# An audio tower on one core: ScalarE scales the normalised heads, GpSimd adds their bias and forms both quantisation scales, and the slots are laid anew

## The chip, the cores and the metric

The kernel runs on one core of a Trainium2 chip. The core has five engines that run side by side, each through its own instructions in order: PE (TensorE, the matrix unit), DVE (VectorE), ACT (ScalarE), POOL (GpSimd) and SP (SyncE, which here only starts DMAs). They wait for each other through semaphores. PE writes its results to PSUM, which DVE and ACT read and POOL does not. The metric is the device time of one execution in microseconds (us). The kernel before takes 1665.57 us (median of 3 runs, 1665.23 to 1668.41).

## The reference

For each of 32 sequences `x` of 128 channels by 375 times:

```
a   = (ewma(x) + ewma(x reversed) reversed) / 2        # alpha 0.1, along the 375 times
h   = a.T @ W.T + b                                     # 375 tokens of 256
n   = layernorm(h)
q, k, v = bitlinear(n, wq/wk/wv)                        # 16 query heads, 8 key heads of 16
o   = softmax(q k^T / 4) v                              # two query heads share a key head
u   = layernorm(o) * ln_g + ln_b                        # the step that is moved
h   = h + bitlinear(u, wo)
f   = layernorm(h)
h   = h + bit(silu(bit(f, w_gate)) * bit(f, w_up), w_down)
bitlinear(x, w): r = rmsnorm(x); s = 127 / max|r| of a row
                 (round(r * s) / s) @ ternary(w).T + bias
```

`bitlinear` and `bit` round rows to whole numbers in -127..127 and weights to -1, 0, 1 times a step. So a row needs a factor (to round with) and a scale (to undo it after the matmul).

## The kernel before, in words

The tokens of a sequence are three tiles of 125 partitions. Attention runs as a pipeline over sequences: iteration `it` of the loop works on five of them at once, each in another stage. EMBED (`it`+3) scans `x`, makes and rounds the tokens. PROJECT (`it`+2) makes q, k, v and splits them into three bf16 parts. MAXIMA (`it`+1) multiplies queries with keys only to take each row's maximum. SCORES (`it`) multiplies again with the maxima subtracted, takes the exponential on ACT and weighs the values on PE. OUTPUT (`it`-1) normalises the heads and rounds them, and CLOSE (`it`-2) projects them and adds them to the tokens (`resid`). From `it` = -3 to -1 and from 31 to 33 only some stages are live.

An iteration has 12 steps (`STEPS`). In step n PE does, in this order, slot 2n, a matmul for a maximum, two for scores, a maximum, two for scores, slot 2n+1, a maximum, the weighing of step n-1, a maximum (L434, L451, L467 of the code before). The maxima go through two PSUM banks (`maxima_ps`): PE may write a third only when DVE has reduced the first (L673). The scores too have two halves: PE writes the next only when ACT has taken the exponential (L519) of the one a step earlier.

Everything else on PE goes through one more PSUM bank, `work_ps`, in numbered slots. The table `USES` says which slot holds which work: the transpose of the rounded tokens (`x01`), q, k, v (`qkv0` to `qkv2`), transposes of keys and queries (`kT`, `q0T`, `q1T`), of the maxima (`shift0`, `shift1`), of the heads (`back0` to `back2`), of the rounded heads (`a01`), the token matmuls (`tok0` to `tok2`) and the output projection (`wo01`, `wo2`). A slot is written only when the one before it has been emptied, by DVE for `tok`, `back` and `wo`, by ACT for the rest. PE takes its instructions in order, so a slot that is not yet free holds the maxima behind it too.

Small work on ACT and DVE hangs on steps in two tables named `extras`: ACT's key (n, k) stands behind exponential k of step n, DVE's key (n, u) behind maximum u. POOL has no steps, only an order (its `iteration`), and waits for what it needs.

The work around the change, before: DVE takes the turned heads out of `work_ps` and divides (`take_heads`, L711 and L713), ACT centres and squares them (L563, L568), POOL multiplies by `ln_g` (`multiply_norm`, L999) and raises the variance to -0.5 (`gain_of_norm`, L1004, L1006), and DVE does `attn * gain + ln_b` in one instruction for each tile (`scale_heads`, L769). Then ACT squares again, DVE takes the largest (`largest_head`, L732) and makes the factor, the product `top` and the scale in three instructions (`scale_factors`, L743, L745, L748, once for the heads and once for the tokens), and POOL rounds (L1020 for heads, L992 for tokens). The semaphores `a_scaled` and `h_scaled` tell of all three.

After the last iteration the second half begins: a feed-forward pipeline over 32 sequences (gate and up matmuls L1207, silu L1268, product L1330, rounding L1393, down L1225). It uses the same PSUM banks and the buffers of attention.

## Time and profile before

| what | us |
|---|---|
| median of the runs | 1665.57 |
| the profiled execution's own time | 1666.93 |
| its span, first to last instruction | 1665.0 |
| PE, DVE, ACT, POOL busy | 1511.6, 1471.5, 1329.0, 1106.2 |
| attention with all stages live | from about 210 to 1210 |
| feed-forward | from about 1293 to the end |

The profiled execution took 1.4 us more than the median. Busy means that an instruction of the engine was running. A busy PE is not a PE at its peak, since matmuls are pipelined and their ends are modelled; PEld, the weight load, shows better when PE has to wait, because each matmul's load is the first thing that does.

### The profile page before, as it was taken

The numbers are of one execution on the slowest core, as the hardware profiler recorded it, in microseconds if no ns is written. First come the engines' busy times: TensorE is split into PE (matmuls) and PEld (weight loads), VectorE is DVE, ScalarE is ACT, GpSimd is POOL, SyncE is SP. The second block draws the span as 40 slices with busy tenths as digits, with TensorE's granted clock in tenths as the row PEclk, the third lists the DMA queues.
The fourth block names the chain that finished last, engine by engine and source line by source line (L and its number), as shares of the span: only waits on it lengthen the run. The fifth ranks groups of instructions, "written<-read, shape, count | busy, mean of one in ns | idle before, by whom it ended". The sixth has DMA issues, their size and how long they took to land.

```text
span 1665.0 us, 38542 instructions
## 1 busy us (share of the span) xinstructions
PE 1511.6 (91%) x10468; PEld 849.1 (51%) x10468; DVE 1471.5 (88%) x3626; ACT 1329.0 (80%) x2597; POOL 1106.2 (66%) x1838
## 2 busy tenths in 40 slices
PE   2689999999999999999999999999996889988996
PEld 1244555555555545555455555555542566666664
DVE  4778999999999999999999999999874899999995
ACT  2357888888888888888888888888877788888885
POOL 1555666666666666666666666666635789888985
PEclk9999999999999999999999999999998999999998
DMA  3433433333333333333334333333311011111111
GB/s 121 140 90 105 110 98 91 104 104 96 103 103 103 102 89 104 101 99 103 101 99 108 89 98 98 108 99 100 102 50 40 20 32 33 37 37 30 34 37 38
DMA packets 115024, 139.69 MB, mean 84 GB/s; under 512 B 8581, under 2 KB 101349, under 8 KB 114466
## 3 DMA queue, kind: packets, MB, share of 16 engines
q1 hardware_dynamic: 113378, 134.43, 29.1%
q10 hardware_dynamic: 1600, 4.72, 0.8%
q8 instruction: 20, 0.33, 0.1%
q14 instruction: 26, 0.21, 0.0%
HBM read 68.81 MB, written 70.31 MB: 84 GB/s over the span
## 4 chain that ended last, share of the span: by engine, by line
PE 35%; POOL 20%; DVE 17%; issue 12%; ACT 11%; DMA 2%; POOLq 1%; DVEq 0%; SPq 0%; ACTq 0%
PE maxima_ps L434 9%; PE heads_ps L467 7%; DVE maxima L673 7%; PE scores_ps L451 5%; ACT probs L519 4%; PE scores_ps L1207 4%; PE work_ps L365 3%; POOL qkv_tokens L1443 3%; POOL resid L1029 3%; POOL probs L1393 2%; PE work_ps L374 2%; DVE resid L725 2%; PE work_ps L1225 2%; DVE attn L769 2%; ACT square_junk L568 2%
## 5 line engine op out<-in xcount | busy, mean ns | idle before, releaser
L673 DVE TENSOR_REDUCE maxima<-maxima_ps 125x1 f32<-125x375 f32 x1536 | 792.1, 541 | 54.9 <-PE maxima_ps L434 48.0
L519 ACT ACTIVATE probs<-scores_ps 125x750 f32<-125x750 f32 x768 | 594.8, 791 | 55.6 <-PE scores_ps L451 52.9
L434 PE MATMUL maxima_ps<-stacks 96*125 96x375 bf16 x1536 | 545.9, 359 | 41.6 <-DVE maxima L673 26.6
L434 PEld LDWEIGHTS maxima_ps<-stacks 96*125 96x125 bf16 x1536 | 207.1, 135 | 430.8 <-DVE maxima L673 293.5
L451 PE MATMUL scores_ps<-stacks 99*125 99x375 bf16 x1536 | 376.1, 326 | 5.7 <-issue 3.1
L467 PE MATMUL heads_ps<-probs,values 125*32 125x375 f32 x3072 | 322.8, 492 | 0.4 <-ACT heads_sb L526 0.3
L451 PEld LDWEIGHTS scores_ps<-stacks 99*125 99x125 bf16 x1536 | 206.5, 137 | 37.4 <-ACT probs L519 9.9
L999 POOL TENSOR_TENSOR attn<-attn,w_vec 125x256 f32<-125x256 f32 x96 | 69.8, 727 | 150.1 <-ACT square_junk L568 150.1
L1330 DVE SCALAR_TENSOR_TENSOR stacks<-scores_ps,f_gate_up_scale,probs 125x512 f32<-125x512 f32 x192 | 136.0, 747 | 12.1 <-ACT probs L1268 10.5
L1268 ACT ACTIVATE probs<-scores_ps,f_gate_up_scale 125x512 f32<-125x512 f32 x192 | 131.5, 685 | 14.4 <-PE scores_ps L1207 10.6
L1393 POOL TENSOR_SCALAR probs<-stacks,f_product_small 125x1024 f32<-125x1024 f32 x96 | 107.2, 1116 | 21.7 <-DVE f_product_small L1347 14.0
L1338 DVE TENSOR_REDUCE f_product_amax<-stacks 125x1 f32<-125x1024 f32 x96 | 116.2, 1211 | 2.2
L1225 PE MATMUL work_ps<-stacks,parts 128*125 128x256 bf16 x768 | 102.2, 276 | 17.5 <-ACT parts L1275 17.5
L1275 ACT ACTIVATE parts<-maxima_ps 128x1000 bf16<-128x1000 int16 x96 | 96.1, 1001 | 15.2 <-PE maxima_ps L1216 15.2
L545 ACT ACTIVATE qkv_tokens<-work_ps,token_scale 125x512 f32<-125x512 f32 x96 | 66.0, 688 | 51.1 <-PE work_ps L384 26.2
L1225 PEld LDWEIGHTS work_ps<-stacks,parts 128*125 128x125 bf16 x768 | 84.6, 137 | 37.6 <-ACT parts L1275 32.5
L467 PEld LDWEIGHTS heads_ps<-probs,values 125*32 125x32 f32 x3072 | 60.6, 108 | 83.8 <-issue 60.6
L975 POOL TENSOR_TENSOR parts<-channels,parts 128x375 bf16<-128x375 f32 x96 | 85.7, 893 | 18.3 <-POOL parts L973 18.1
L1207 PE MATMUL scores_ps<-stacks,x_ints_t 128*125 128x512 bf16 x384 | 96.4, 388 | 1.7 <-DVE stacks L1330 0.9
L971 POOL TENSOR_TENSOR channels<-channels,parts 128x375 f32<-128x375 f32 x96 | 85.5, 890 | 17.6 <-POOL parts L969 17.6
L1207 PE MATMUL scores_ps<-stacks 128*125 128x512 bf16 x384 | 93.9, 380 | 0.1
L1020 POOL TENSOR_SCALAR attn<-attn,a_small 125x256 f32<-125x256 f32 x96 | 44.5, 479 | 67.2 <-DVE a_small L745 67.2
(128 smaller groups left out, 2667.2 us busy)
## 6 DMA issues: line engine op xcount, KB each, us to landing
stacks<-q_scratch SPq DMA_DIRECT2D x64, 562.5 KB, 4.7
q_scratch<-parts SPq DMA_DIRECT2D x64, 281.2 KB, 3.2
stacks<-k_scratch SPq DMA_DIRECT2D x64, 281.2 KB, 5.2
q_scratch<-parts SPq DMA_DIRECT2D x64, 187.5 KB, 3.8
out<-qkv_tokens SPq DMA_DIRECT2D x32, 375.0 KB
k_scratch<-parts SPq DMA_DIRECT2D x32, 281.2 KB, 3.2
x_sb<-x SPq DMA_DIRECT2D x32, 187.5 KB, 4.7
k_scratch<-parts SPq DMA_DIRECT2D x32, 187.5 KB, 3.8
```

The source lines that it names most:

```text
L434: nc.tensor.matmul(maxima_ps[0:P, u % 2, 0:T], q_stack[parity][0:ROWS, head, tile_cols(t)], k_stack[parity][0:ROWS, head // 2, :], start=T ...
L451: last = nc.tensor.matmul(scores_ps[0:P, k, g, 0:T], k_stack[parity][:, 2 * q + k, tile_cols(t)], q_stack[parity][:, 4 * q + 2 * k + g, :] ...
L467: last = nc.tensor.matmul(heads_ps[32 * i:32 * (i + 1), 0:T], values[parity][:, t, 2 * q + i // 2, :], probs[:, t, i, :], start=(t == 0), ...
L519: nc.scalar.activation(probs[:, n % TILES, 2 * k:2 * k + 2, :], scores_ps[0:P, k, :, 0:T], ACT.Exp, scale=float(D) ** -0.5).then_inc(probs ...
L673: nc.vector.tensor_reduce(maxima[:, t, head:head + 1], maxima_ps[0:P, u % 2, 0:T], axis=AX.X, op=ALU.max)\
L1207: last = nc.tensor.matmul(gate_up_ps[0:P, c, which, :], x_ints_t[parity][:, half, tile_cols(t)], gu[:, half, c0:c0 + CHUNK], start=(half = ...
L1225: last = nc.tensor.matmul(down_ps[0:P, 0:E], product_t[:, j, :], down_w[:, j, :], start=(j == 0), stop=(j == NJ - 1))
L1268: nc.scalar.activation(silu[:, c, :], gate_up_ps[0:P, c, 0, :], ACT.Silu, scale=gate_up_scale[parity][:, 0, t:t + 1]).then_inc(silu_ready, 1)
L1275: nc.scalar.activation(product_t[:, :, :], turned_ps[:, buffer, :, 0:P].bitcast(INT16), ACT.Copy).then_inc(copied, 1)
L1330: nc.vector.scalar_tensor_tensor(out=product[:, t, CHUNK * c:CHUNK * (c + 1)], in0=gate_up_ps[0:P, c, 1, :], scalar=gate_up_scale[parity][ ...
L1338: nc.vector.tensor_reduce(product_amax[:, col], product[:, t, :], axis=AX.X, op=ALU.max, apply_absolute_value=True).then_inc(product_amax_ ...
L1393: ts(product_ints[:, t, :], product[:, t, :], product_small[:, 1, t:t + 1], MAGIC, ALU.mult, ALU.add)\
```

## The change

Five things change. First, `scale_heads` on DVE becomes `gain_heads` on ACT (a copy with a scale per row) and `add_norm_bias` on POOL. Second, `scale_factors` on DVE becomes `factors` (one instruction); the product and the scale are made on POOL in `scale_heads` and `scale_tokens`, behind the rounding. Third, the table of slots and both `extras` tables are laid anew, the second scan goes to step 3, and POOL's order is another. Fourth, at the start the token weights have a semaphore of their own, the other vectors come later in SP's queue, and the preparation of the weights is spread over the steps. Fifth, the first tile of the feed-forward (gate, up, product, rounding) is issued inside the last-but-one iteration.

```diff
-    (0, "x01", PROJECT),
+    (1, "x01", PROJECT),
...
-            def scale_heads(t, o):
-
-                if t == 0:
-                    dve.wait_ge(a_step, o * A_STEPS + 2)
-                dve.wait_ge(a_multiplied, o * TILES + t + 1)
-                nc.vector.scalar_tensor_tensor(out=attn[:, t, :], in0=attn[:, t, :], scalar=a_small[:, 1, t:t + 1],
-                                               in1=vec("ln_b"), op0=ALU.mult, op1=ALU.add).then_inc(a_affine, 1)
...
+            def gain_heads(t, o):
+                act.wait_ge(a_multiplied, o * TILES + t + 1)
+                if t == 0:
+                    act.wait_ge(a_step, o * A_STEPS + 2)
+                nc.scalar.activation(attn[:, t, :], attn[:, t, :], ACT.Copy, scale=a_small[:, 1, t:t + 1]).then_inc(a_gained, 1)
...
+            def add_norm_bias(t, o):
+                wait_alone(pool, a_gained, o * TILES + t + 1, passed)
+                tt(attn[:, t, :], attn[:, t, :], vec("ln_b"), ALU.add).then_inc(a_affine, 1)
...
-                nc.vector.tensor_tensor(top, gain, amax[:, :], ALU.mult).then_inc(done, 1)
-                dve.wait_ge(done, b * SCALE_STEPS + 2)
...
+            def scale_heads(o, parity):
+
+                wait_alone(pool, u_amax_ready, (o + 1) * (TILES + 1), passed)
...
+                tt(a_small[:, 5, :], a_small[:, 3, :], u_amax[:, :], ALU.mult).then_inc(a_top, 1)
+                wait_alone(pool, a_top, o + 1, passed)
...
+                ts(out_scale[parity][:, 0, :], a_small[:, 5, :], MIN_AMAX, w.step[0:P, WO:WO + 1], ALU.max, ALU.mult)\
+                    .then_inc(a_scaled, 1)
...
-                (1, 1): [(scan, 1, EMBED)],
...
+                (3, 0): [(scan, 1, EMBED)],
+                (5, 0): [(largest_head, 0, OUTPUT)],
+                (5, 2): [(largest_head, 1, OUTPUT)],
...
+                    add_norm_bias(0, o)
+                    add_norm_bias(1, o)
...
                 if live(it, PROJECT):
                     split_parts(0, c)
+                if live(it, OUTPUT):
+                    add_norm_bias(2, o)
+                if live(it, PROJECT):
+                    split_parts(1, c)
...
+                    scale_heads(o, 1 - parity)
...
-        def project_rows():
+        def project_first_tile():
             pe.wait_ge(weights_loaded, 32)
-            run(pe, iteration)
-
-        return lambda: turn_x(0), project_rows
+            for c in range(2):
+                gate_up(0, 0, c, 0)
+
+        return lambda: turn_x(0), project_first_tile, lambda: run(pe, iteration)
```

In the diff `gain_heads` stands in ACT's part, `add_norm_bias` and the new `scale_heads` in POOL's, and `scale_tokens` is the twin of `scale_heads`. The new slots are: 1 `x01`, 2 `shift1`, 3 to 5 `back0` to `back2`, 6 to 8 `qkv0` to `qkv2`, 9 `tok0`, 10 `kT`, 11 `tok1`, 12 `q0T`, 14 `tok2`, 15 `wo01`, 18 `shift0`, 20 `q1T`, 22 `wo2`, 23 `a01`. Before they were: 0 `x01`, 2 `qkv0`, 3 `shift1`, 4 `qkv1`, 5 to 7 `back0` to `back2`, 8 `tok0`, 9 `qkv2`, 10 `kT`, 11 `tok1`, 12 `q0T`, 13 `tok2`, 15 `wo01`, 16 `q1T`, 18 `shift0`, 20 `wo2`, 21 `a01`. ACT's new table: centring and squaring of the heads in steps 1 to 3, the three scalings behind the exponentials (4, 0), (4, 1) and (5, 0), the squares of the scaled heads behind (5, 0), (5, 1) and (6, 1). DVE's: the largest of the heads in (5, 0), (5, 2) and (8, 0), of the tokens in (6, 0), (7, 0) and (9, 0), the factors in (9, 1) for the tokens and (10, 1) for the heads.

On DVE, in the middle of an iteration with all stages but EMBED and PROJECT live. Before (names as above; `a_small` holds the small factors of the heads, `u_amax` their largest values):

```order
L673 TENSOR_REDUCE maxima<-maxima_ps 125x1 x5
L769 SCALAR_TENSOR_TENSOR attn<-attn,a_small,w_vec 125x256
L673 TENSOR_REDUCE maxima<-maxima_ps 125x1 x2
L769 SCALAR_TENSOR_TENSOR attn<-attn,a_small,w_vec 125x256
L673 TENSOR_REDUCE maxima<-maxima_ps 125x1 x5
L769 SCALAR_TENSOR_TENSOR attn<-attn,a_small,w_vec 125x256
L673 TENSOR_REDUCE maxima<-maxima_ps 125x1 x2
L732 TENSOR_REDUCE u_amax<-attn 125x1
```

The same place now:

```order
L694 TENSOR_REDUCE maxima<-maxima_ps 125x1 x11
L753 TENSOR_REDUCE u_amax<-attn 125x1
L694 TENSOR_REDUCE maxima<-maxima_ps 125x1 x2
L753 TENSOR_REDUCE u_amax<-attn 125x1
L694 TENSOR_REDUCE maxima<-maxima_ps 125x1 x7
```

The three scalings are gone from between the maxima, and the largest value of a tile is taken as soon as that tile is ready.

On ACT, steps 4 and 5 of an iteration with all stages live, before (L563 centres the tokens, L550 empties `kT` and `q0T`, L568 squares):

```order
L563 ACTIVATE h_centred<-resid,h_sum 125x256
L545 ACTIVATE qkv_tokens<-work_ps,token_scale 125x512
L519 ACTIVATE probs<-scores_ps 125x750
L549 REGISTER_ALU
L550 ACTIVATE channels<-work_ps,w_qk_bias,w_scale 128x375
L519 ACTIVATE probs<-scores_ps 125x750 x2
L588 REGISTER_ALU
L568 ACTIVATE square_junk,h_squares<-h_centred 125x256
L563 ISA
L563 ACTIVATE h_centred<-resid,h_sum 125x256
L550 ACTIVATE channels<-work_ps,w_qk_bias,w_scale 128x375
```

The same steps now (L607 is the new scaling):

```order
L607 ACTIVATE attn<-attn,a_small 125x256
L561 REGISTER_ALU
L562 ACTIVATE channels<-work_ps,w_qk_bias,w_scale 128x375
L531 ACTIVATE probs<-scores_ps 125x750
L607 ACTIVATE attn<-attn,a_small 125x256
L580 ACTIVATE square_junk,u_squares<-attn 125x256
L600 REGISTER_ALU
L580 ACTIVATE square_junk,h_squares<-h_centred 125x256
L531 ACTIVATE probs<-scores_ps 125x750
L575 ISA
L575 ACTIVATE h_centred<-resid,h_sum 125x256
L580 ACTIVATE square_junk,u_squares<-attn 125x256
```

Between the exponentials of step 5 there now stand three passes over a tile where none stood, and two more behind the second one.

On POOL, from the power of the variance on, before (L969 to L975 split the keys; what follows is the shift of the maxima):

```order
L1006 TENSOR_TENSOR a_small<-a_small,w_power 125x3
L999 TENSOR_TENSOR attn<-attn,w_vec 125x256
L98 REGISTER_ALU
L969 TENSOR_SCALAR parts<-channels 128x375
L98 ISA
L971 TENSOR_TENSOR channels<-channels,parts 128x375
L98 REGISTER_ALU
L973 TENSOR_SCALAR parts<-channels 128x375
L98 REGISTER_ALU
L975 TENSOR_TENSOR parts<-channels,parts 128x375
```

The same place now (L1015 adds the bias, L979 to L985 split the keys, then the queries):

```order
L1022 TENSOR_TENSOR a_small<-a_small,w_power 125x3
L1015 TENSOR_TENSOR attn<-attn,w_vec 125x256 x2
L98 REGISTER_ALU
L979 TENSOR_SCALAR parts<-channels 128x375
L98 ISA
L981 TENSOR_TENSOR channels<-channels,parts 128x375
L98 REGISTER_ALU
L983 TENSOR_SCALAR parts<-channels 128x375
L98 REGISTER_ALU
L985 TENSOR_TENSOR parts<-channels,parts 128x375
L1015 TENSOR_TENSOR attn<-attn,w_vec 125x256
L979 TENSOR_SCALAR parts<-channels 128x375
```

The third tile's bias stands behind the whole splitting of the keys; before, nothing of the heads stood between the power and the rounding on POOL except one multiplication by `ln_g`.

## Rows read from the trace of the kernel before

**Rows 1.** The page, busy us of each engine with share and count.

```profile
PE 1511.6 (91%) x10468; PEld 849.1 (51%) x10468; DVE 1471.5 (88%) x3626; ACT 1329.0 (80%) x2597; POOL 1106.2 (66%) x1838
```

**Rows 2.** Busy time by stretch: us, then busy (count) of PE, PEld, DVE, ACT, POOL.

```profile
283.16:1136.56 853.40, 827.00 (x5732) 435.02 (x5735) 801.35 (x2048) 721.90 (x1427) 558.24 (x991) 1.00 0.36 100
```

**Rows 3.** The chain that ended last, in order of time: start, us, what.

```profile
283.16 1.74 POOL resid L1029
...
1136.56 1.68 POOL resid L1029
```

**Rows 4.** Groups of instructions from 283.16 to 1136.56: columns as the page's part 5.

```profile
L673 DVE TENSOR_REDUCE maxima<-maxima_ps 125x1 f32<-125x375 f32 x1105 | 569.7, 541 | 22.1 <-PE maxima_ps L434 17.4
L519 ACT ACTIVATE probs<-scores_ps 125x750 f32<-125x750 f32 x553 | 429.2, 791 | 29.9 <-PE scores_ps L451 28.1
...
L434 PEld LDWEIGHTS maxima_ps<-stacks 96*125 96x125 bf16 x1104 | 146.8, 133 | 300.4 <-DVE maxima L673 203.4 <-issue 70.7
...
L999 POOL TENSOR_TENSOR attn<-attn,w_vec 125x256 f32<-125x256 f32 x69 | 50.2, 727 | 105.8 <-ACT square_junk L568 105.8
L545 ACT ACTIVATE qkv_tokens<-work_ps,token_scale 125x512 f32<-125x512 f32 x69 | 47.5, 689 | 33.7 <-POOL values L933 20.9 <-PE work_ps L384 12.8
L769 DVE SCALAR_TENSOR_TENSOR attn<-attn,a_small,w_vec 125x256 f32<-125x256 f32 x69 | 47.1, 682 | 11.5 <-POOL a_small L1006 11.5
...
L690 DVE TENSOR_TENSOR_SCAN backward<-w_decay,x_ends,x_sb 128x375 f32<-128x375 f32 x23 | 35.1, 1527 | 0.0
...
L563 ACT ACTIVATE attn<-attn,a_sum 125x256 f32<-125x256 f32 x69 | 34.9, 506 | 21.3 <-DVE attn L713 21.3
...
L1020 POOL TENSOR_SCALAR attn<-attn,a_small 125x256 f32<-125x256 f32 x69 | 32.0, 479 | 51.8 <-DVE a_small L745 51.8
L725 DVE SCALAR_TENSOR_TENSOR resid<-work_ps,out_scale,resid 125x256 f32 x69 | 31.4, 479 | 4.3 <-PE work_ps L411 2.8
L713 DVE SCALAR_TENSOR_TENSOR attn<-work_ps,sum_inverse 125x256 f32<-125x256 f32 x69 | 29.3, 424 | 2.4
L699 DVE SCALAR_TENSOR_TENSOR resid<-work_ps,w_vec 125x256 f32 x69 | 28.7, 416 | 1.7
...
L732 DVE TENSOR_REDUCE u_amax<-attn 125x1 f32<-125x256 f32 x69 | 28.2, 408 | 0.0
...
L687 DVE TENSOR_TENSOR_SCAN average<-w_decay,x_ends,x_sb 128x375 f32<-128x375 f32 x23 | 23.0, 998 | 0.8
...
L711 DVE RECIPROCAL sum_inverse<-work_ps 125x16 f32<-125x16 f32 x69 | 17.3, 250 | 6.1 <-PE work_ps L365 6.1
...
L748 DVE SCALAR_TENSOR_TENSOR out_scale<-a_small,w_step 125x3 f32<-125x3 f32 x23 | 3.7, 161 | 0.8
...
L745 DVE TENSOR_TENSOR a_small<-a_small,u_amax 125x3 f32<-125x3 f32 x23 | 3.5, 154 | 0.0
```

**Rows 5.** DVE in order of time: start, us of the merged row, what [idle before].

```profile
658.03 2.02 DVE L673 TENSOR_REDUCE maxima<-maxima_ps 125x1 f32<-125x375 f32 x4
659.97 1.59 DVE L690 TENSOR_TENSOR_SCAN backward<-w_decay,x_ends,x_sb 128x375 f32<-128x375 f32 x1
...
1242.28 2.05 DVE L673 TENSOR_REDUCE maxima<-maxima_ps 125x1 f32<-125x375 f32 x4 [0.52 <-PE maxima_ps L434]
1244.85 0.55 DVE L673 TENSOR_REDUCE maxima<-maxima_ps 125x1 f32<-125x375 f32 x1 [0.52 <-PE maxima_ps L434]
```

**Rows 6.** ACT in order of time, step 4 of the same iteration.

```profile
670.04 0.52 ACT L563 ACTIVATE h_centred<-resid,h_sum 125x256 f32 x1
670.44 0.70 ACT L545 ACTIVATE qkv_tokens<-work_ps,token_scale 125x512 f32<-125x512 f32 x1
```

**Rows 7.** The chain that ended last, from 0 to 135 us.

```profile
12.81 1.94 DVE sums L814 x4
...
26.38 4.39 DVE sums L814 x2
```

**Rows 8.** The same chain where the feed-forward begins.

```profile
1292.64 3.66 PE scores_ps L1207 x8
```

More of the change, by code:

```diff
@@ L66 @@
 USES = [
-    (0, "x01", PROJECT),
-    (2, "qkv0", PROJECT),
-    (3, "shift1", SCORES),
-    (4, "qkv1", PROJECT),
-    (5, "back0", OUTPUT),
-    (6, "back1", OUTPUT),
-    (7, "back2", OUTPUT),
-    (8, "tok0", EMBED),
-    (9, "qkv2", PROJECT),
+    (1, "x01", PROJECT),
+    (2, "shift1", SCORES),
+    (3, "back0", OUTPUT),
+    (4, "back1", OUTPUT),
+    (5, "back2", OUTPUT),
+    (6, "qkv0", PROJECT),
+    (7, "qkv1", PROJECT),
+    (8, "qkv2", PROJECT),
+    (9, "tok0", EMBED),
     (10, "kT", PROJECT),
@@ L475, in iteration @@
                     pe.wait_ge(constants_set, CONSTANTS)
-                    pe.wait_ge(small_sums, 4)
-                    nc.tensor.matmul(maxima_ps[:, 0, 0:4], ones, sums[:, 0:4], start=True, stop=True).then_inc(small_total, 1)
-                    pe.wait_ge(vectors_loaded, 48)
-                if isinstance(it, int) and it == -PROJECT:
-                    pe.wait_ge(small_set, 1)
+                    pe.wait_ge(tokens_loaded, 32)
                 if isinstance(it, int) and it == -MAXIMA:
@@ L483, in iteration @@
                 for n in range(STEPS):
+                    if isinstance(it, int) and it == -EMBED and n == 8:
+                        pe.wait_ge(small_sums, 4)
+                        nc.tensor.matmul(maxima_ps[:, 0, 0:4], ones, sums[:, 0:4], start=True, stop=True).then_inc(small_total, 1)
+                    if isinstance(it, int) and it == -PROJECT and n == 1:
+                        pe.wait_ge(small_set, 1)
+                    if isinstance(it, int) and it == B and n == 1:
+                        pe.wait_ge(heads_copied[QUADS - 1], B)
+                        turn_first_rows()
                     if isinstance(it, int) and it == B and n == 4:
-                        turn_first_rows()
+                        pe.wait_ge(probs_ready[STEPS // 2 - 1], B * 4)
+                        project_first_tile()
                     slot(2 * n, it)
@@ L785, in head_factors @@
                 dve.wait_ge(u_amax_ready, (o + 1) * (TILES + 1))
-                scale_factors(a_small, a_small[:, 3, :], u_amax, out_scale[parity][:, :, :], w.step[0:P, WO:WO + 1], a_scaled, o)
+                if not isinstance(o, int) or o > 0:
+                    dve.wait_ge(a_quantised, o)
+                factors(a_small, a_factored)
             def token_factors(_, d):
@@ L1041, in iteration @@
                 if live(it, MAXIMA):
+                    split_parts(2, m)
+                if live(it, OUTPUT):
+                    add_bias(o)
+                if live(it, MAXIMA):
                     scale_values(m, 1 - parity)
-                    split_parts(2, m)
+                if live(it, OUTPUT):
+                    multiply_norm((0,), o)
+                    multiply_norm((1,), o)
                 if live(it, EMBED):
@@ L1175, in finishing, with gating @@
         return (it, 0) if t == 2 else (it - 1, t + 1)
+    def gating(it, t):
+        return live(it, GATE) and not (isinstance(it, int) and it == 0 and t == 0)
     def sync(sp):
@@ L1245, in iteration @@
                     turn_product(fb, ft, parity if t != 1 else 1 - parity)
-                if t < 2 and live(it, GATE):
+                if t < 2 and gating(it, t):
                     gate_up(it, t, 0, parity)
-                if live(it, GATE):
+                if gating(it, t):
                     gate_up(it, t, 1, parity)
@@ L1302, in iteration @@
                     copy_turned(fb, ft, parity if t != 1 else 1 - parity)
-                if t < 2 and live(it, GATE):
+                if t < 2 and gating(it, t):
                     gate(it, t, 0, parity)
-                if live(it, GATE):
+                if gating(it, t):
                     gate(it, t, 1, parity)
@@ L1319, in square_rows, with gate_first_tile @@
             square((0, 1, 2), b)
-        return lambda: square_rows(0), lambda: copy_x(0, 0), lambda: square_rows(1), lambda: run(act, iteration)
+        def gate_first_tile():
+            for c in range(2):
+                gate(0, 0, c, 0)
+        return lambda: square_rows(0), lambda: copy_x(0, 0), gate_first_tile, lambda: square_rows(1), lambda: run(act, iteration)
     def vector(dve):
@@ L1379, in iteration, with multiply_first_tile @@
                     largest_row(it + NORM)
-                if live(it, GATE):
+                if gating(it, t):
                     largest(it, t)
-        return (lambda: means(0, B - 3), lambda: largest_row(0), lambda: factor_of_x(0), lambda: largest_row(1),
+        def multiply_first_tile():
+            for c in range(2):
+                multiply(0, 0, c, 0)
+            largest(0, 0)
+        return (lambda: means(0, B - 3), lambda: largest_row(0), lambda: factor_of_x(0), lambda: largest_row(1), multiply_first_tile,
                 lambda: means(B - 3, B), lambda: run(dve, iteration))
```

179 lines of the change are left out of this document (100 added, 79 removed).

## The prediction

> **What bounds the kernel now.** The page's busy shares come first: PE, DVE and ACT are all at 80% or more, so no single engine stands out [rows 1]. Then the busy time of a stretch in which every stage is live, cut at the same POOL instruction of the chain of waits (`add_bias`, once an iteration), so that it holds 23 whole iterations [rows 2, 3]. 853.40 / 23 gives a period of 37.10 us, of which PE is busy 35.96, DVE 34.84, ACT 31.39 and POOL 24.27. PE's 35.96 is no floor: in the groups of that stretch the weight load of the maxima waits 203.4 us for DVE's reductions, 8.84 us an iteration, more than any other wait on PE [rows 4]. The reductions wait for PE only 17.4 us in 23 iterations. So DVE holds PE in most steps, and DVE's own 34.84 of 37.10 is the bound.
>
> A step in which DVE has nothing but its four maxima shows the second bound: four starts lie 1242.28 to 1244.85, 2.57 us, with 0.52 of idle time while PE weighs values [rows 5]. A DVE instruction costs about 0.08 less than its length, since the next starts before it ends (658.03 + 2.02 against a start at 659.97), so four maxima take 1.94 [rows 5]. A step is then the larger of 2.57 and 1.94 plus DVE's other work in it. That other work, each mean less 0.08: a turned head tile 0.63 (L711 and L713), a token tile 0.34 (L699), a largest value 0.33 (L732), a projected tile 0.40 (L725), a scaling 0.60 (L769) and 0.50 of waiting before the first (11.5 / 23), the second scan 1.45 (L690) [rows 4]. For the reciprocals behind the third largest I put 0.25 and for a factor trio 0.35, for one factor 0.10 (estimates from the 0.15 to 0.25 of L711, L745 and L748).
>
> Steps 1 to 11 before, by that rule: 3.39 (scan), 3.20 (two head tiles), 2.91, 3.04 (scaling and its wait), 3.21, 3.21, 3.07, 2.57, 3.02, 2.87, 2.57, in sum 33.06. With step 0 (first scan, about 3.04, the same in both kernels) that is 36.10, 1.0 short of what was measured; the rest is waits that the rule doesn't hold, and I leave it in both.
>
> **The change part by part.** DVE loses three scalings, 47.1 / 23 = 2.05 us, their wait of 0.50, and the product and scale of heads and tokens, (3.5 + 3.7) / 23 twice, 0.63 [rows 4]. The new tables spread what is left. Steps 1 to 11 after: 3.20 (two head tiles), 2.57, 3.39 (scan), 2.57, 2.94 (two largest, a token tile), 2.61, 3.07 (`wo01`), 2.57, 2.62, 2.57, 2.57, in sum 30.68. So 2.38 less by the rule.
>
> The scan may give more. The same instruction takes 998 ns forward and 1527 backward, and the backward one runs while POOL splits queries [rows 4]. In step 3 POOL is waiting for this very scan (its `add_scans` is next), so 0.53 of it can go: 2.38 to 2.91, and I take 2.65. The Trainium skill (SBUF — State Buffer, Who interferes with whom) says that a DVE instruction with two SBUF inputs and a GpSimd one that reads SBUF shut each other out for the whole instruction, and that one with a single SBUF input does not meet it. The 1527 against 998 agrees. By it the three longer POOL additions would cost DVE nothing, as its maxima read PSUM, and the sum would take the whole 2.91, 8 us more over the run than by my middle.
>
> ACT gains three passes, nearest L563 at 506 ns; ACT too starts the next about 0.12 early (670.04 + 0.52 against 670.44) [rows 4, 6]. A bare copy could be as short as a step of that, 0.39. On average it has room, 31.39 + 3 × 0.506 = 32.9. Bunched it has not: steps 3 to 6 now hold 8 exponentials at 0.67, 5 emptyings of the bank at 0.57 (`qkv0` to `qkv2`, `kT`, `q0T`, by L545) and 13 passes or copies at 0.39, 13.3 us, where there were 8, 3 and 11, 11.4. DVE wants only 11.0 to 11.5 there. ACT falls behind by about 2.0. Most of that is hidden, since PE needs an exponential back only a step later (2.57 less its 0.79), and steps 7 to 9 hold little on ACT. But behind a late emptying of `kT` stands slot 11 in PE's order, and behind that the maxima. Cost: 0 if the slack holds all, 2.0 if none; I take 0.8, below the middle, because a whole step of slack lies against the lag, and not 0, because slot 11 has no such slack.
>
> New waits: ACT's first scaling waits for POOL's power, which now stands behind `add_scans`; the queue behind it holds the exponentials. From the squares of the third tile, ACT has about four instructions (2.5 us) before it, POOL a product of 0.73, a small one and the power, about 2.0, so nothing is charged. The old wait of `qkv0` for POOL's values, 20.9 / 23 = 0.9 us on ACT, goes as `qkv0` moves from slot 2 to slot 6 [rows 4]; it is not counted, since it lay in a step that the scan set.
>
> POOL gains 3 × 0.727 and four small instructions (0.2 to 0.48 each, the upper end L1020) [rows 4]. Its tail, from the heads' factor in step 10 over six roundings at 0.479 and the four small ones to the shifting of the maxima, takes about 6.3 us (2.9 for the roundings, the rest estimated from nine small ones at 0.2 with a gap as long behind most of them), and has the rest of step 10, step 11 and step 0 until slot 2 of the next iteration, about 7: no charge.
>
> An iteration then is 37.10 − 2.65 + 0.8 = 35.25. With 31 iterations in which maxima and scores are both live, 31 × 1.85 = 57.
>
> At the start, the first token matmul waits for DVE's sums of the small weights at 12.81, and the two sums of the big ones delay the second sequence's scan at 26.38 [rows 7]. Both go off the path (1.94 and 4.39), but ACT still waits for the small weights before its first pass, and the last big sums now come together at the end: 6 us, between 2 and 10. At the feed-forward's start the first tile's gate and up matmuls, 3.66 us for two halves at 1292.64, lie under the end of attention [rows 8]; in the last iteration with scores, which ACT fills, three passes of 0.39 are added: 2.4, between 0 and 4.
>
> Sum: 57 + 6 + 2.4 = 65 off the profiled 1666.93, 1602; the median of the runs lies 1.4 lower, so 1600.
>
> **The rivals.** *ACT hides its bunch*: the whole 2.91 or a little more arrives. For it: ACT's average share. Against: the 13.3 in 11.3 us. 31 × 2.9 + 8 = 98, 1568.
>
> *ACT's bunch becomes the bound*: the lag of 2.0 comes through whole, as each bank slot waits for ACT and DVE now waits for a biased tile in (5, 0), (5, 2) and (8, 0) with the maxima queued behind. 31 × 0.65 + 8 = 28, 1637. The third tile's bias behind a whole splitting of keys speaks for it.
>
> *POOL becomes the bound, slower than before*: POOL is busy 24.27 + 2.2 + about 1.0 = 27.5. Of its 12.8 idle, 6.85 is two waits (105.8 and 51.8 over 23) for ACT's squares and DVE's factor; the rest, 6.0, is mostly between its own dependent instructions and stays, with 0.8 for the new ones [rows 2, 4]. That makes 34.3, and from 2.8 us of kept waits on it is slower than 37.10. The waits for the scaling and the bias are new, and POOL's order is rigid. With 4 us kept: 38.3, 31 × 1.2 − 8 = 29 slower, 1695. Against it: POOL waited because it was ahead.
>
> *It does nothing in the steady part*, the two extra hops (ACT, POOL) taking what DVE gives: only the ends remain, 1666.9 − 8 − 1.4 = 1657.
>
> **How the numbers follow.** Forecast 0.55 (1580 to 1618, from 1.3 to 2.5 us an iteration), ACT hides it 0.12, ACT bound 0.20, nothing 0.05, POOL bound 0.08. The range leaves out the slower case and the far ends: 1568 to 1642. About 0.2%, 3.3 us, is what a measurement of this kernel can tell from no change. Faster by more: 0.90, from all cases but POOL's and a little of "nothing"; within 0.2%: 0.02; slower: 0.08.
>
> **What would show it.** Right: a period near 35.2 between two `add_bias`; PE's wait for the reductions well below 8.84 us an iteration; DVE's busy time near 31.6 an iteration; the second scan near 1.0; on ACT, exponentials of steps 5 and 6 that start late and waits on PE's bank slots there. POOL's wait for ACT's squares shrinks. Wrong: waits of DVE's largest (L753) or of ACT's squares on POOL's bias of more than 1 us an iteration, POOL over 90% busy, or a shift slot that waits for POOL at the start of an iteration.

## The result, and the profile after

The changed kernel takes 1640.9 us (median of 4 runs, 1638.72 to 1643.22) against 1665.4 (4 runs, 1663.33 to 1668.41): a ratio of 0.985, 95% interval 0.984 to 0.987. The forecast was 1600. The direction is right; 24.5 us came of 65. The profiled execution took 1643.22 us.

Busy shares on the page of the changed kernel, against [rows 1]: DVE and PE are less busy, ACT and POOL more.

```profile
PE 1489.7 (91%) x10468; PEld 859.4 (52%) x10468; DVE 1401.3 (85%) x3402; ACT 1363.4 (83%) x2693; POOL 1196.1 (73%) x2062
```

Where the 23.6 us between the two profiled spans lie, read from DVE's first and last reductions: DVE in order of time, first of the kernel before, then of the changed one.

```profile
58.24 0.98 DVE L673 TENSOR_REDUCE maxima<-maxima_ps 125x1 f32<-125x375 f32 x2
```

```profile
51.35 1.00 DVE L694 TENSOR_REDUCE maxima<-maxima_ps 125x1 f32<-125x375 f32 x2
```

The last reduction starts at 1244.85 in the kernel before [rows 5]; in the changed one it stands here:

```profile
1217.65 0.55 DVE L694 TENSOR_REDUCE maxima<-maxima_ps 125x1 f32<-125x375 f32 x1 [0.52 <-PE maxima_ps L442]
```

So the start gives 6.9 us (6 forecast); the 32 iterations with maxima give 1186.6 − 1166.3 = 20.3 (57 forecast), of which 3.6 in the second iteration alone; behind the last reduction 420.2 became 423.7, which loses 3.5 (2.4 were to be gained).

The steady part, busy time by engine over 23 iterations between two POOL additions (`add_bias`, 276.82 and 1119.96), as [rows 2] for the kernel before:

```profile
276.82:1119.96 843.14, 808.79 (x5728) 442.37 (x5726) 750.02 (x1887) 744.87 (x1496) 622.94 (x1152) 1.00 0.36 102
```

The period is 843.14 / 23 = 36.66 us, where 35.25 was forecast and 37.10 was before: 0.44 of 1.85. DVE did lose its work (32.61 busy an iteration against 34.84). PE is busy 35.17 and idle only 1.49; at the forecast period it would have been idle for 0.08. The groups of that stretch, against [rows 4]:

```profile
L694 DVE TENSOR_REDUCE maxima<-maxima_ps 125x1 f32<-125x375 f32 x1105 | 574.9, 542 | 58.7 <-PE maxima_ps L442 48.7
...
L442 PE MATMUL maxima_ps<-stacks 96*125 96x375 bf16 x1104 | 381.8, 349 | 14.3 <-DVE maxima L694 13.7
L442 PEld LDWEIGHTS maxima_ps<-stacks 96*125 96x125 bf16 x1103 | 145.8, 133 | 257.1 <-DVE maxima L694 157.3 <-issue 70.6
...
L966 POOL TENSOR_TENSOR shift_rest<-shift_rest,shift_parts 125x24 f32<-125x24 f32 x46 | 26.1, 568 | 8.4 <-POOL shift_parts L964 8.4
L711 DVE TENSOR_TENSOR_SCAN backward<-w_decay,x_ends,x_sb 128x375 f32<-128x375 f32 x23 | 25.3, 1100 | 0.0
...
L373 PE MATMUL work_ps<-w_ident,shift_parts 125*24 125x125 bf16 x138 | 15.3, 219 | 18.0 <-POOL shift_parts L970 18.0
```

DVE now waits for PE 48.7 us in 23 iterations, not 17.4; the weight loads wait for DVE 157.3, not 203.4. The second scan fell from 1527 ns to 1100. New is the last row: PE itself waits 18.0 us, 0.78 an iteration, for the split of the maxima (`split_shift`: POOL splits the maxima of one half of the heads into three bf16 parts, in five small instructions that each need the one before).

The mean length of each step in us, from the starts of DVE's reductions in 22 iterations of each trace, beside the prediction's rule for the changed kernel ("rule, after"):

| step | 0 | 1 | 2 | 3 | 4 | 5 | 6 | 7 | 8 | 9 | 10 | 11 |
|---|---|---|---|---|---|---|---|---|---|---|---|---|
| before | 3.09 | 3.39 | 3.58 | 3.08 | 3.40 | 3.32 | 3.01 | 3.23 | 2.67 | 2.95 | 2.68 | 2.69 |
| rule, after | 3.04 | 3.20 | 2.57 | 3.39 | 2.57 | 2.94 | 2.61 | 3.07 | 2.57 | 2.62 | 2.57 | 2.57 |
| after | 3.78 | 3.58 | 2.70 | 3.13 | 3.30 | 3.26 | 3.00 | 3.06 | 2.65 | 2.64 | 2.95 | 2.62 |
| e7 (below) | 3.10 | 3.58 | 2.70 | 3.15 | 3.28 | 3.32 | 3.00 | 3.05 | 2.66 | 2.63 | 2.95 | 2.64 |
| e12 (below) | 3.07 | 3.58 | 2.55 | 3.15 | 3.31 | 3.16 | 3.00 | 3.05 | 2.66 | 2.63 | 2.95 | 2.62 |

Step 0 is 0.69 longer than before, though nothing on DVE was added to it. The chain of waits of the changed kernel across the start of an iteration says why (start, us, what):

```profile
706.56 0.23 PE work_ps L419 x2
...
707.06 0.49 DVE resid L746 x2
...
708.17 1.38 POOL h_centred L1004 x3
709.54 0.17 POOL h_small L1058
...
710.65 0.21 POOL shift_rest L962
...
711.05 0.22 POOL shift_parts L964
...
711.44 0.91 POOL shift_rest L966
...
712.53 0.22 POOL shift_parts L968
...
712.92 0.24 POOL shift_parts L970
...
713.21 0.34 PE work_ps L373 x3
```

POOL's tail (`quantise_tokens`, `scale_tokens`) runs into the five dependent steps of `split_shift(1)`, the split of the second half, and PE waits for these with slot 2. One subtraction, L966, takes 0.91 there. POOL and then DVE in the iteration before it:

```profile
674.20 0.21 POOL L964 TENSOR_SCALAR shift_parts<-shift_rest 125x24 bf16<-125x24 f32 x1 [0.20 <-POOL shift_rest L962]
674.60 0.97 POOL L966 TENSOR_TENSOR shift_rest<-shift_rest,shift_parts 125x24 f32<-125x24 f32 x1 [0.18 <-POOL shift_parts L964]
```

```profile
674.54 1.00 DVE L708 TENSOR_TENSOR_SCAN average<-w_decay,x_ends,x_sb 128x375 f32<-128x375 f32 x1
675.46 0.98 DVE L694 TENSOR_REDUCE maxima<-maxima_ps 125x1 f32<-125x375 f32 x2
677.20 0.55 DVE L694 TENSOR_REDUCE maxima<-maxima_ps 125x1 f32<-125x375 f32 x1 [0.76 <-PE maxima_ps L442]
```

The subtraction starts 0.06 behind the first scan and ends with it; the same instruction takes 0.23 in the first half's split, at 662.39, where no scan runs. Behind that, DVE waits 0.76 for PE.

The meeting with the scan is not new. In the kernel before, another of the five instructions (L958) met it, and PE read the result in slot 3:

```profile
657.46 0.66 POOL L958 TENSOR_SCALAR shift_parts<-shift_rest 125x24 bf16<-125x24 f32 x1 [0.20 <-POOL shift_rest L956]
660.06 0.33 PE L365 MATMUL work_ps<-w_ident,shift_parts 125*24 125x125 bf16 x3 [0.26 <-ACT qkv_tokens L545]
```

There the five took 2.3 us on average and ended 2.6 behind the last maximum, 1.5 before PE read them; PE waited for ACT and not for POOL. Now they take 2.5 and end 3.0 behind it. What is new is that slot 2 stands half a step earlier than slot 3.

### The profile page after: what moved, and what is told of

It is laid out like the page before. It is cut to its first block, busy times and chain, and to the rows that moved or that the text cites. A ratio compares the mean times of both kernels' runs of the same rounds, so it can differ in the third digit from the quotient of the medians.

```text
span 1641.4 us, 39159 instructions
## 1 busy us (share of the span) xinstructions
PE 1489.7 (91%) x10468; PEld 859.4 (52%) x10468; DVE 1401.3 (85%) x3402; ACT 1363.4 (83%) x2693; POOL 1196.1 (73%) x2062
## 4 chain that ended last, share of the span: by engine, by line
PE 50%; POOL 20%; issue 11%; DVE 8%; ACT 3%; POOLq 2%; DMA 1%; DVEq 0%; SPq 0%; ACTq 0%
PE maxima_ps L442 13%; PE heads_ps L475 11%; PE scores_ps L459 10%; PE work_ps L373 5%; PE scores_ps L1263 4%; POOL qkv_tokens L1509 3%; DVE maxima L694 3%; POOL probs L1459 2%; PE work_ps L392 2%; PE work_ps L382 2%; POOL h_centred L1004 2%; DVE resid L746 2%; PE work_ps L1281 2%; POOL shift_rest L966 1%; POOL channels L1477 1%
## 5 line engine op out<-in xcount | busy, mean ns | idle before, releaser
L442 PE MATMUL maxima_ps<-stacks 96*125 96x375 bf16 x1536 | 537.6, 356 | 32.3 <-DVE maxima L694 24.2
L1325 ACT ACTIVATE probs<-scores_ps,f_gate_up_scale 125x512 f32<-125x512 f32 x192 | 131.4, 685 | 13.7 <-PE scores_ps L1263 9.9
L1015 POOL TENSOR_TENSOR attn<-attn,w_vec 125x256 f32<-125x256 f32 x96 | 69.8, 728 | 46.2 <-ACT attn L607 46.2
L985 POOL TENSOR_TENSOR parts<-channels,parts 128x375 bf16<-128x375 f32 x96 | 85.3, 888 | 17.9 <-POOL parts L983 17.9
L1011 POOL TENSOR_TENSOR attn<-attn,w_vec 125x256 f32<-125x256 f32 x96 | 69.8, 727 | 27.6 <-ACT square_junk L580 27.6
L382 PE MATMUL work_ps<-w_tok,average 128*125 128x256 f32 x192 | 68.2, 439 | 14.6 <-DMA w_vec<-vectors 8.4
```

Of the source, the lines that this page charges most:

```text
L382: last = nc.tensor.matmul(work_ps[0:P, 0:E], average[:, tile_cols(t)], w.tokw[:, :], start=True, stop=True)
L442: nc.tensor.matmul(maxima_ps[0:P, u % 2, 0:T], q_stack[parity][0:ROWS, head, tile_cols(t)], k_stack[parity][0:ROWS, head // 2, :], start=T ...
L1325: nc.scalar.activation(silu[:, c, :], gate_up_ps[0:P, c, 0, :], ACT.Silu, scale=gate_up_scale[parity][:, 0, t:t + 1]).then_inc(silu_ready, 1)
```

## Experiments

The expectations name these theories. S: the split of the second half's maxima, on POOL, holds slot 2 and with it the period. A: ACT's bunch in steps 3 to 6 does, the rival of the prediction whose time lies nearest. P: PE's own work does. D: DVE's, by the rule of the prediction. The rest is named where it first stands. Each kernel is the changed one with one edit unless it says otherwise; `[...]` and `...` mark what is cut from the code. Times are medians of 4 or 5 runs. A ratio is to the kernel before as it was measured beside that kernel, where it took 1664.7 to 1668.4, so kernels are best compared by their ratios; the changed kernel is 1640.9, ratio 0.985 (0.984 to 0.987). A period is that of 23 iterations between two `add_bias` starts of its trace.

**e1_scan_late**

```diff
-                (0, 1): [(scan, 0, EMBED)],
+                (0, 3): [(scan, 0, EMBED)],
```

> The first scan runs behind the fourth maximum of step 0 instead of the second; nothing else moves. Theory S (the split sets the period: last maximum on DVE, five dependent splitting steps on POOL, transposition of the second half's shifts in slot 2 on PE): one subtraction of that split takes 0.97 us instead of 0.23 beside the first scan; it gets 0.23 back, the period falls from 36.67 to about 35.95, 31 x 0.7 = 22 us, 1619 us (1612 to 1628). Theory A (ScalarE's bunch in steps 3 to 6 sets it): the scan is not in it, 1641 us, or up to 9 more where the scan now delays step 1. Theory P (PE at its floor already): 1641 us.

1646.0 us, ratio 0.988 (0.986 to 0.990), period 36.78: a miss. PE's wait for the split did go, 18.0 to 3.0 us in 23 iterations. But the scan now lies beside the splitting of queries, its mean rose from 1002 to 1343 ns, and PE's wait for the reductions from 13.7 to 28.1. The collision was moved, not removed.

**e2_short_split**

```diff
+                if half == 1:
+                    for i, steps in enumerate((1, 2, 2)):
+                        ts(part(i), maxima[...], -1.0, 0.0, ALU.mult, ALU.add).then_inc(done, steps)
+                    return
```

> Leaves out part of the computation: the second half's maxima are not split into remainders, the three parts are written from the maximum itself by three independent instructions, so that the chain of five dependent ones (2.8 us) takes about 0.6. Theory S: PE's wait in slot 2 goes whole, the period falls to PE's busy time of 35.2, at most 35.6 where DVE's waits stay: 31 x 1.1 to 1.5 = 33 to 46 us, 1600 us (1594 to 1609). Theory A: 1641 us, at most 5 less. Theory P (no wait of PE is worth anything): 1641 us.

1629.4 us, ratio 0.978 (0.977 to 0.980), period 36.23. The wait in slot 2 is real, but worth 0.43 an iteration here, not 1.1 to 1.5: with the split out of the way, step 0 is still 3.34, and PE's chain of waits there runs through the maximum behind DVE's first scan.

**e3_no_act_scaling** (`gain_heads` left out on ACT, its entries out of the table; `add_norm_bias` waits for `a_step`)

> Leaves out part of the computation: ScalarE's three scaling passes over the heads; POOL's bias waits for its own power instead. Theory S: steady part unchanged (period 36.67 within 0.15); in the last iteration with scores the exponentials no longer stand behind a pass that waits for the power, so that PE's clock doesn't fall there: 3 to 5 us less, 1637 us (1631 to 1641). Theory A: 1.5 us an iteration less on ScalarE in its bunch, the period falls by 0.65 or more: 1620 us or less.

1634.7 us, ratio 0.981 (0.979 to 0.983). Period 36.57, only 0.09 less, although ACT's busy time fell by 1.05. ACT's bunch does not set the period of the changed kernel by itself. From the last reduction to the feed-forward's second tile the trace has 50.8 us instead of 56.0; not all of that is the passes', since e5, which has them, has 52.9 (see e8).

**e4_no_first_tile** (`gating` back to `live(it, GATE)`, the four calls for the first tile out)

> The first feed-forward tile is computed behind the attention again, as in the kernel before; the rest is the changed kernel. From the traces: in the changed kernel its products on DVE stand about 1.9 us ahead of the reading of wo2 in the last iteration, and its matmuls save 3.6 behind. Theory S (the late start of the feed-forward comes from the last iteration with scores, where PE's clock falls): 1.6 us slower, 1642.5 us (1640 to 1646). Rival F (the tile itself costs what the feed-forward's start lost): 3.5 us faster, 1637 us.

1643.1 us, ratio 0.987 (0.985 to 0.989): the intervals overlap with the changed kernel's, and the profiled spans are 1641.0 and 1641.4. The first tile does not cost the 3.5 us. The spans alone hide what it earns, since PE's clock fell at the end of attention in the changed kernel's trace and not in this one (see e8). The third tile's first matmul starts 58.8 us behind the last reduction, and 56.8 in e5, which has the first tile and kept the clock: 2.0 earned, of the 3.66 that were put down.

**e5_less_pe** (the first sequence keeps all its columns)

```diff
+                    cols = E if isinstance(b, int) and b < 1 else 64
-                    last = nc.tensor.matmul(work_ps[0:P, 0:E], average[:, tile_cols(t)], w.tokw[:, :], start=True, stop=True)
+                    last = nc.tensor.matmul(work_ps[0:P, 0:cols], average[:, tile_cols(t)], w.tokw[:, 0:cols], start=True, stop=True)
...
-                    for half in range(HALVES):
-                        last = nc.tensor.matmul(work_ps[0:P, :], x_ints_t[:, half, tile_cols(t)], w.qkv[:, half, :],
-                                                start=(half == 0), stop=(half == HALVES - 1))
+                    last = nc.tensor.matmul(work_ps[0:P, :], x_ints_t[:, 0, tile_cols(t)], w.qkv[:, 0, :], start=True, stop=True)
```

> Leaves out part of the computation: the token matmuls write 64 of 256 columns, the qkv matmuls take one of their two halves; DVE, ScalarE and GpSimd do all they did. PE's own work in the slots falls by about 3 x 0.45 + 3 x 0.2 = 1.9 us an iteration. Theory P (a step lasts PE's 2.25 us of maxima, scores and values plus the work of its slots, wherever DVE isn't longer): steps 2 to 5 get shorter, by 1.3 to 1.5 together: 31 x 1.4 = 43 us, 1598 us (1590 to 1610). Theory D (the rule of the prediction: a step is 2.57 or 1.94 plus DVE's other work): PE's slots are not in it, 1641 us.

1628.8 us, ratio 0.977 (0.975 to 0.980), period 36.29. PE lost only 0.65 us of busy time an iteration, not 1.9: the narrow token matmul still takes 0.44 of 0.69 us. 0.37 of the 0.65 came out. Step 4 fell from 3.30 to 3.10, step 5 rose from 3.26 to 3.38.

**e6_less_dve** (`largest` reads `src[:, t, 0:16]`)

> Leaves out part of the computation: the six largest-value reductions of an iteration read 16 of 256 columns, about 1.8 us less on DVE in an iteration. Theory P: it helps only in step 7, where DVE ends last: 0.3 to 0.4 us an iteration, 11 us, 1630 us (1624 to 1638). Theory D: by the rule steps 5 to 9 lose 0.78, 24 us, 1617 us; if DVE is the bound throughout, 1.8 x 31 = 56 us, 1585 us.

1639.0 us, ratio 0.983 (0.981 to 0.986), period 36.56. DVE's busy time fell by 1.0 an iteration, the period by 0.1. Of steps 5 to 9 only step 7 got shorter by more than 0.01 (3.06 to 2.96). DVE is no longer the bound of the others, which is what the prediction had taken it for.

**e7_short_chain** (nothing left out)

```diff
-  ts(shift_rest[...], maxima[...], -1.0, 0.0, ALU.mult, ALU.add).then_inc(done, 1)
-  ts(part(0), shift_rest[...], 1.0, 0.0, ALU.mult, ALU.add).then_inc(done, 1)
-  tt(shift_rest[...], shift_rest[...], part(0), ALU.subtract).then_inc(done, 1)
+  top = maxima[...]
+  ts(part(0), top, 1.0, 0.0, ALU.mult, ALU.add).then_inc(done, 2)
+  tt(shift_rest[...], top, part(0), ALU.subtract).then_inc(done, 1)
...
-  nc.gpsimd.memset(k_stack[p][ROWS:SHIFT_ROWS, :, :], 1.0)
+  nc.gpsimd.memset(k_stack[p][ROWS:SHIFT_ROWS, :, :], -1.0)
...
   split_shift(1, s)
+  scale_tokens(c)          # was behind quantise_tokens(d), at the end of the iteration before
```

> The same results from four splitting steps instead of five (the minus sign moves into the rows of ones), and the tokens' scale is formed behind the split of the second half, not before it. The chain from the last maximum to slot 2 shortens by 0.4 for the step, up to 0.2 for the earlier start and 0.74 because the subtraction no longer lies beside the scan. Theory S in its reduced size (the wait in slot 2 is worth 0.44 us an iteration, as the short split showed, then DVE sets step 0): 0.3 to 0.44 us an iteration, 1629 us (1626 to 1636). If the subtraction still meets the scan: 1636 us.

1626.1 us, ratio 0.975 (0.972 to 0.977), period 36.07. Step 0 is back at 3.10. POOL in order of time, and then the group of slot 2 on PE:

```profile
666.43 0.21 POOL L963 TENSOR_SCALAR shift_parts<-maxima 125x24 bf16<-125x24 f32 x1 [0.79 <-DVE maxima L694]
666.82 0.23 POOL L965 TENSOR_TENSOR shift_rest<-maxima,shift_parts 125x24 f32<-125x24 f32 x1 [0.18 <-POOL shift_parts L963]
667.25 0.21 POOL L967 TENSOR_SCALAR shift_parts<-shift_rest 125x24 bf16<-125x24 f32 x1 [0.20 <-POOL shift_rest L965]
667.65 0.64 POOL L969 TENSOR_TENSOR shift_parts<-shift_rest,shift_parts 125x24 bf16<-125x24 f32 x1 [0.18 <-POOL shift_parts L967]
```

```profile
L373 PE MATMUL work_ps<-w_ident,shift_parts 125*24 125x125 bf16 x138 | 15.3, 219 | 0.0
```

POOL now waits for the last maximum, 0.79, instead of being behind it, and PE's wait for the split is 0.0 where it was 18.0. The 0.59 an iteration is more than the 0.3 to 0.44 expected. The split still meets the scan, with its last subtraction (0.64 instead of 0.23), but ends in time, so getting clear of the scan was not what helped.

**e11_four_steps** (e7 without the moved `scale_tokens`)

> Same results; only the split in four steps, with the tokens' scale ahead of it as in the changed kernel. If the step left out and the collision with the scan are what the chain gained: 0.5 us an iteration or more of the 0.6, 1628 us (1625 to 1632). If the earlier start (GpSimd's tail, which ends 0.25 us behind the last maximum) was half of it: 1634 us.

1631.6 us, ratio 0.979 (0.978 to 0.981), period 36.26, step 0 3.36. So of e7's 0.59 the split in four steps gives 0.40 and POOL's shorter tail the other 0.19, between the two expectations.

**e8_last_on_dve** (`gain_heads` is skipped on ACT where `it >= B - 1`; there DVE does it at step 4)

```diff
+  nc.vector.tensor_scalar(attn[:, t, :], attn[:, t, :], a_small[:, 1, t:t + 1], None, ALU.mult).then_inc(a_gained, 1)
```

> Same results; in the last two iterations with heads DVE, which has no maxima there, does the three scaling passes instead of ScalarE. Theory C (ScalarE's passes hold back the exponentials there, PE waits, its clock falls to 0.5 for some 7 us): PE's waits of 0.5 to 1.0 us for exponentials go, the clock stays, 4 to 5 us less: 1636 us (1633 to 1639). Rival (the late start is the output chain of the last sequence alone): 1641 us, at most 1 less.

1639.0 us, ratio 0.983 (0.981 to 0.985): the intervals overlap with the changed kernel's. From the last reduction to the third tile's first matmul the trace has 55.3 us, the changed kernel's 60.0, the kernel before 55.4. What happened there in the changed kernel: ACT, then PE in order of time, and then the granted clock (last but two of each row).

```profile
1230.13 0.51 ACT L607 ACTIVATE attn<-attn,a_small 125x256 f32<-125x256 f32 x1 [0.49 <-POOL a_small L1022]
```

```profile
1231.37 0.53 PE L459 MATMUL scores_ps<-stacks 99*125 99x375 bf16 x2 [0.97 <-ACT probs L531]
...
1233.93 0.88 PE L459 MATMUL scores_ps<-stacks 99*125 99x375 bf16 x2 [0.79 <-ACT probs L531]
```

```profile
1230.00:1234.00 4.00, 2.24 (x15) 0.67 (x15) 0.84 (x2) 3.87 (x9) 2.87 (x4) 0.97 0.00 0
1234.00:1238.00 4.00, 4.00 (x17) 1.93 (x18) 0.00 (x0) 3.35 (x9) 1.16 (x4) 0.50 0.00 0
```

With scaling passes between its exponentials, ACT kept PE idle for 1.76 of 4 us (1230 to 1234); then the clock stood at 0.50, which is 1.2 GHz, and a pair of score matmuls took 0.88 instead of 0.53. But e5 has the same passes, and in the last iterations its edit touches nothing. Its two stretches at the same distance from the last reduction, with the later of the two waits, and then e8's first:

```profile
1214.22:1218.22 4.00, 2.25 (x15) 0.67 (x15) 0.84 (x2) 3.88 (x9) 2.87 (x4) 1.00 0.00 1
1218.22:1222.22 4.00, 4.00 (x29) 1.67 (x30) 1.27 (x6) 3.84 (x10) 1.79 (x4) 1.00 0.00 0
```

```profile
1218.14 0.53 PE L458 MATMUL scores_ps<-stacks 99*125 99x375 bf16 x2 [0.79 <-ACT probs L530]
```

```profile
1227.73:1231.73 4.00, 3.47 (x25) 1.04 (x26) 2.15 (x5) 3.69 (x9) 3.36 (x5) 1.00 0.00 0
```

The waits of e5 are those of the changed kernel, and its clock stays at 1.00. So it does in e2, e4, e6, e7, e9 and e11, whose passes cause the same waits; it fell there in the traces of the changed kernel and of e1 alone. So theory C holds for the waits, which shrink in e8 from 1.76 to 0.53, and is not shown for the clock: what made it fall is open. Up to the third tile e5 has 56.8 us. So the three passes cost 1.5 (56.8 against 55.3), and the other 3.2 (60.0 against 56.8) stand beside the lower clock.

**e9_less_pe_work** (on e7; inside the loop `back1` and `back2` turn one block of four; qkv takes one half)

> The short chain of four steps as base (1626 us, period 36.07), and part of PE's computation left out: the second and third head tiles turn one of four blocks, the qkv matmuls take one of their two halves; DVE, ScalarE and GpSimd do all they did. PE loses about 2 x 0.33 + 3 x 0.2 = 1.3 us an iteration in steps 1 to 4. Theory P (in these steps PE's slots set the length): steps 1 to 4, 12.7 us together, fall towards the 11.7 of the prediction's rule, 0.6 to 0.9 us an iteration, 18 to 28 us, 1603 us (1597 to 1610). Theory D (DVE sets them): 1626 us.

1623.4 us, ratio 0.974 (0.973 to 0.976), period 36.03, only 0.04 below e7, although PE's busy time fell by 0.44 (1.3 expected). Step 2 became 0.15 shorter (2.70 to 2.55) and step 5 0.12 longer (3.32 to 3.44). Theory P fails as the sole cause. The chain of waits shows what stands right behind PE:

```profile
673.75 0.72 POOL attn L1008
...
674.84 0.88 POOL a_small L1019
...
675.75 0.02 ACT attn L605
...
676.16 0.21 ACT probs L529
...
676.84 0.45 ACT h_centred L573
...
677.63 0.65 ACT channels L560
...
678.33 0.70 PE work_ps L382 x2
```

POOL's product and power, ACT's queue from its first scaling to the emptying of `kT`, then slot 11 on PE (`tok1`): the path that the prediction named for ACT's bunch.

**e12_less_pe_and_act** (e9, and `gain_heads` left out as in e3)

> As the run with less PE work on the short chain (1623 us, period 36.03), and ScalarE's three scaling passes left out as well. Neither alone moved the period by more than 0.1. Theory J (in steps 3 to 6 PE's queue and ScalarE's bunch are equally long, each hides the other): together steps 3 to 6 fall from 12.9 to between 11.8 and 12.3, the period to 34.9 to 35.4, 20 to 35 us, 1594 us (1588 to 1604). Theory G (a chain through GpSimd, its bias, products and power, sets these steps): period 35.9 or more, 1619 us or more.

1607.6 us, ratio 0.966 (0.964 to 0.967), period 35.72: 0.31 less than e9, where less PE work alone gave 0.04 (on e7) and the passes alone 0.09 (on the changed kernel). Of steps 3 to 6 only step 5 moved: 3.32 in e7, 3.44 in e9, 3.16 here, and 3.16 in e3 too. So what e9 lost again in step 5 is gone with the passes: the two hide each other in part, in step 5. The size is not the 0.6 to 1.1 that theory J expected, and 35.72 lies below the 35.9 of theory G. e7 without the passes and with all of PE's work was not run. What holds step 6 at 3.00 is open; only e5 has it shorter (2.91), with step 7 longer by as much.

**e10_all_three** and **e13_squares_later** (nothing left out; e10 is e7, e8 and DVE's `multiply_first_tile()` moved from the start of step 11 to the end of that iteration; e13 adds to e10 that the squares of biased heads move from steps 5 and 6 to 7 and 8 on ACT)

> Same results; the short chain of four steps, the last two iterations' scaling on DVE, and DVE's products of the first feed-forward tile behind the reading of wo2 instead of ahead of it. If the gains add: 1626 less 2 to 4 for the scaling and up to 1.9 for the products, 1621 us (1618 to 1625). If the end of attention is held by something else: 1626 us.

> Same results; on top of the three corrections (1620 us) ScalarE forms the squares of the biased heads two steps later, in steps 7 and 8, where it waits for PE. ScalarE's bunch loses 1.8 us in steps 5 and 6. Theory J: PE's queue is as long there, 0.05 to 0.2 us an iteration, 1617 us (1613 to 1620). If ScalarE alone sets steps 4 to 6: 0.5 us or more, 1604 us. If GpSimd's gain of the heads is now late: slower, 1626 us.

1620.0 us, ratio 0.972 (0.971 to 0.973), and 1620.8, ratio 0.974 (0.972 to 0.975). e10 is the fastest kernel that leaves nothing out, 21 us below the changed kernel, and its third tile starts 53.3 us behind the last reduction. e13's period is 36.02 against 36.09, at the lower end of theory J's 0.05 to 0.2, and its time adds nothing that can be told from no change. That ACT alone sets steps 4 to 6 (0.5 or more) is ruled out.

## Why the prediction was right and wrong

**Right.** The start gave 6.9 (6 forecast): the first token matmul starts at 8.41 instead of 15.30. DVE's relief is there: the sum of its instructions fell by 2.87 us an iteration. Its busy time fell by less, to 32.61 and not 31.6: the sum of lengths was to fall by 3.2 (2.05, 0.63 and 0.53 of the scan), and seven instructions fewer also take away about 0.08 each of overlap. The second scan fell from 1527 ns to 1100, near the 1000 forecast. POOL's wait for ACT's squares shrank (105.8 to 13.4 in 23 iterations). POOL did not become the bound: 622.94 / 23 = 27.1 busy.

**The step that failed** is the one on POOL's tail: it "takes about 6.3 us", "and has the rest of step 10, step 11 and step 0 until slot 2 of the next iteration, about 7: no charge". The 6.3 hold the split of the maxima as if it could follow the roundings at once. But the split needs the last maximum, which comes only at the end of step 11. The rest of the tail ends 0.23 to 0.30 behind that maximum, the five steps of the split then take 2.5, and PE, which comes to slot 2 about 2.3 behind it (e7), waits 0.78 an iteration. In slot 3, which PE reached 4.0 to 4.4 behind it in the kernel before, the split would have been in time; no run puts it back there. That is the last of the prediction's signs of being wrong, a shift slot that waits for POOL at the start of an iteration. It cost 0.69 in step 0; e7 gets 0.59 an iteration back, 31 × 0.59 = 18 us, and in the ratios 0.010 of 1666, 17. With it 0.025 of 1666, 42 us, come of the 65. Nor are the other small instructions that I put at 0.2 all so short: `token_scale` takes 0.31, `out_scale` 0.32.

**The rule for the steps.** It counts DVE and a floor of 2.57, and no work of PE's slots or of ACT. "PE's 35.96 is no floor" was true of the kernel before and could not hold down to 35.25, where PE, busy 35.17, would hardly ever have waited; e6 took 1.0 from DVE and got 0.1. In steps 4 to 6 the rule gives 8.12, the trace 9.56; of these 1.44 I had charged 0.8 for ACT's bunch, and before the rule was already 0.27 short there. So 0.37 was missed. That it is ACT's is not shown: e3, without the passes, gives 0.09 back, e12 with less PE work 0.31. The path behind a late `kT` is there (e9), but it is a part of what fills these steps. The step that ends with the reading of `wo2` is 2.95 long, step 9 before and step 10 now; the rule took the larger of 2.57 and the work with the reading, and hid the reading's 0.40, where the trace has nearly their sum. The step with two head tiles keeps the 0.38 by which the rule was short in the kernel before.

Together, each less what the rule already missed there before: step 0 0.69, steps 4 to 6 0.37, steps 9 to 11 0.59, the others −0.23 (with the 0.27 that the forecast added for the scan). That is, within rounding, the 1.41 between 36.66 and 35.25. Only the first of these was undone by an experiment, most of it by e7; the others are read from the table.

**The end.** 2.4 was to be gained where the feed-forward begins; 3.5 was lost. The first tile does lie under the end of attention, and earns 2.0 to the third tile (e4 against e5). ACT's scaling, priced at three passes of 0.39, costs 1.5 (e5 against e8), and 3.2 more stand beside a clock of 0.50, of which it is not shown that the passes caused it. Where the clock did not fall, 421.1 (e5) and 421.9 us (e6) lie behind the last reduction, against 420.2 before: a loss of 0.9 to 1.7 and not of 3.5. So part of the 3.5 belongs to a fall that most traces don't have. DVE's products, in front of the reading of `wo2`, cost about 2 (55.3 in e8, 53.3 in e10), as the changed kernel's chain shows:

```profile
1264.93 1.42 DVE stacks L1391 x2
...
1266.37 1.23 DVE f_product_amax L1399
...
1268.49 0.60 PE work_ps L373 x4
```

**The rivals.** 1637 for ACT's bunch lay closest to 1640.9, but that is luck: it lets ACT's lag of 2.0 through whole, which leaves a gain of 0.65 an iteration where 0.44 came, and e3, without the passes, gets only 0.09 back. POOL as the bound, a steady part without a gain and the whole 2.91 are out, at 27.1 busy of 36.66 and with 0.44 gained.

## What to carry to other kernels

A rule fitted to the engine that ends last holds only down to the next engine's queue: before a gain of 5% is believed, set the forecast period beside the busy time of every other engine, and sum the next engine's work step by step. A table that moves a slot earlier also moves a deadline: follow what the slot waits for back to its first cause, and count each dependent small instruction with its gap. In the last iterations, where one engine has nothing left to do, passes moved to the engine that is still full cost at once what they last: 1.5 us for three. And before an event of one trace, such as a fall of the clock, is put down to a cause, look whether it is there in every trace that has the cause.

## What the runs showed of the hardware

A scan on DVE, with two SBUF inputs, and a subtraction on POOL took turns in either order: the subtraction of 24 columns took 0.97 instead of 0.23 behind the start of the scan, and the scan 1.66 instead of 1.00 behind the start of the queries' subtraction (e1). The Trainium skill (SBUF — State Buffer, Who interferes with whom) says so of a DVE instruction with two SBUF inputs and a GpSimd instruction that reads SBUF; the prediction used it for the second scan and the additions, and not for the small instruction on the path. The prediction also left out a condition of that section: one with a single SBUF input is free of it only outside the 2-port perf modes. No run here shows those modes.

The granted clock of TensorE fell to 0.50 (1.2 GHz) at the end of 4 us with PE busy for 2.24 of them in the changed kernel, and stayed at 1.00 through and behind 4 us with PE busy for 2.25 in e5.

A token matmul with a quarter of the columns still took 0.44 us of 0.69 (e5).
